# The front of the third routing and twelve batches' choice and scatters, moved into the loop of the channel heads

## The edit

The heads' block gets the router's front: at each batch VectorE finishes the mean and variance of a batch whose sum is complete, GpSimd takes the root, ScalarE normalises, TensorE transposes and multiplies with the router, ScalarE takes the exponential. The loop runs eight steps (one batch) longer. The choice is made in the loop too, for batches 0 to 6 from the third step of batch 9 on, for batches 7 to 11 from the third step of batch 14 on; their slots are given from the second step of batches 11 and 15. GpSimd issues the 48 scatters of batches 0 to 11 in its iterations 13 to 18 (6, 6, 6, 10, 10, 10). The mixture keeps the choice, the slots and the 16 scatters of batches 12 to 15, and the list of tiles. The ranking of the groups takes fewer, wider instructions, and the products with the weights come after the slots. Scratch tiles lie elsewhere.

```diff
+    FIRST, LAST = 7, 12
...
-    def channel_heads():
+    def channel_heads(rt, scattered):
...
+            groups = ((0, FIRST), (FIRST, LAST))
+            count_in = (11, 15)
+            scatters = [(t, i) for t in range(LAST) for i in range(4)]
+            scatter_in = {13: 6, 14: 6, 15: 6, 16: 10, 17: 10, 18: 10}
...
-            block = st.enter_context(nc.Block())
+            block = st.enter_context(nc.Block(no_gpsimd_drain=True))
...
-                for t in range(-AHEAD, N * (NB + 1) + 2):
+                for t in range(-AHEAD, N * (NB + 2) + 2):
...
+                make_before(pool, rt, tri_ready)
...
-                for b in range(NB):
-                    if b >= 2:
-                        pool.wait_ge(st_ready, N * (b - 1))
-                    keys(b)
-                    if b >= 2:
-                        pool.wait_ge(pv_done, C * (b - 1))
-                    queries_side(b)
+                def roots(r):
+                    pool.wait_ge(var_ready, r + 1)
+                    if r >= 2:
+                        pool.wait_ge(r_normed, r - 1)
+                    step(nc.gpsimd.tensor_tensor(rr[:, r % 2, :], vv[:, r % 2, :], neg_half[:, 0:1], ALU.pow))
+                    nc.gpsimd.tensor_scalar(off[:, r % 2, :], mv[:, r, 0:1], rr[:, r % 2, :], -1.0, ALU.mult,
+                                            ALU.mult).then_inc(rooted, 1)
+
+                def scatter(t, i):
+                    if i == 0 and t in (0, FIRST):
+                        pool.wait_ge(placed, 2 if t == 0 else 4)
+                    pool.indirect_dma_start(out=slots_in, in_=xn_wide[:, t, :], in_offset=None,
+                                            out_offset=bass.IndirectOffsetOnAxis(ap=row_in[:, t, i:i + 1], axis=0)
+                                            ).then_inc(scattered, 16)
+
+                step = Chain(pool, pool_own)
+                sent = iter(scatters)
+                for b in range(NB + 3):
+                    if there(b):
+                        if b >= 2:
+                            pool.wait_ge(st_ready, N * (b - 1))
+                        keys(b)
+                        if b >= 2:
+                            pool.wait_ge(pv_done, C * (b - 1))
+                        queries_side(b)
+                    if there(b - 3):
+                        roots(b - 3)
+                    for t, i in itertools.islice(sent, scatter_in.get(b, 0)):
+                        scatter(t, i)
...
+                def logits_taken(b):
+                    if there(b - 3):
+                        pe.wait_ge(l_taken, b - 2)
+                    if b in count_in:
+                        pe.wait_ge(cnt_copied, count_in.index(b) + 1)
+
+                def turn_routed(r):
+                    pe.wait_ge(r_normed, r + 1)
+                    for c in range(C):
+                        last = nc.tensor.transpose(T[:, L + c * P:L + (c + 1) * P], xn[:, r, c * P:(c + 1) * P], ident[:])
+                    last.then_inc(r_turned, 1)
+
+                def logits(r):
+                    pe.wait_ge(rx_ready, r + 1)
+                    for c in range(C):
+                        last = nc.tensor.matmul(T[:, L:L + NE], xT[:, r % 2, c, :], router[:, c, :], start=(c == 0),
+                                                stop=(c == C - 1))
+                    last.then_inc(l_ready, 1)
+
+                def count(g):
+                    chosen = rt["sel"][:, slice(*groups[g])]
+                    n = NE * (groups[g][1] - groups[g][0])
+                    pe.wait_ge(tri_ready, 2)
+                    pe.wait_ge(sel_ready, g + 1)
+                    nc.tensor.matmul(T[:, L + NE:L + NE + n], rt["before"][:], flat(chosen), start=True, stop=True)
+                    nc.tensor.matmul(T[:, L + NE + n:L + NE + 2 * n].rearrange("p (e t) -> p e t", e=NE), ones[:],
+                                     chosen.rearrange("p t e -> p e t"), start=True, stop=True).then_inc(counted, 1)
...
+                    if n == 0 and there(b - 2):
+                        pe.wait_ge(added, b - 1)
+                    if n == 0 and there(b - 3):
+                        logits(b - 3)
+                    if n == 0 and b in count_in:
+                        count(count_in.index(b))
+                    if n == 2:
+                        logits_taken(b)
...
+                    if n == 6 and there(b - 2):
+                        turn_routed(b - 2)
...
+                    if n == 1 and there(b - 3):
+                        act.wait_ge(l_ready, b - 2)
+                        if b in count_in:
+                            act.wait_ge(counted, count_in.index(b) + 1)
+                        nc.scalar.activation(rt["lg"][:, b - 3, :], T[:, L:L + NE], ACT.Exp, scale=-1.0
+                                             ).then_inc(l_taken, 1)
+                    if n == 5 and there(b - 2):
+                        act.wait_ge(rooted, b - 1)
+                        nc.scalar.activation(xn[:, b - 2, :], x[:, b - 2, :], ACT.Identity, bias=off[:, b % 2, :],
+                                             scale=rr[:, b % 2, :]).then_inc(r_normed, 1)
...
+                    if n == 7 and there(b - 2):
+                        act.wait_ge(r_turned, b - 1)
+                        if b >= 4:
+                            act.wait_ge(l_ready, b - 3)
+                        nc.scalar.copy(flat(xT[:, b % 2]), T[:, L:2 * L]).then_inc(rx_ready, 1)
...
+                route_step = Chain(dve, route_own)
+
+                def choosing(g):
+                    yield from bias_scores(route_step, rt, *groups[g])
+                    yield from best_groups(route_step, rt, *groups[g])
+                    yield from choose(3, dve, route_step, rt, *groups[g], sel_ready)
+
+                def placing(g):
+                    n = NE * (groups[g][1] - groups[g][0])
+                    counts = rt["pairs"][:, 0:2 * n]
+                    dve.wait_ge(counted, g + 1)
+                    dve.wait_ge(l_taken, count_in[g] - 2)
+                    nc.vector.tensor_copy(counts, T[:, L + NE:L + NE + 2 * n]).then_inc(cnt_copied, 1)
+                    yield from place_tokens(3, dve, route_step, rt, *groups[g], (cnt_copied, g + 1),
+                                            counts[:, 0:n].rearrange("p (t e) -> p t e", e=NE),
+                                            counts[:, n:2 * n].rearrange("p (e t) -> p e t", e=NE), placed)
+                    yield from share_out(3, route_step, rt, *groups[g])
+
+                routing = {0: iter(()), 1: iter(())}
                 for t, b, n in steps():
                     s = t + AHEAD - 1
                     if n == 0 and there(b - 2):
+                        if there(b - 3):
+                            dve.wait_ge(rx_ready, b - 2)
                         add(b - 2)
                     if n == 1 and there(b - 2):
                         dve.wait_ge(added, b - 1)
-                        nc.vector.bn_stats(stats[:, b - 2, :], x[:, b - 2, :])
+                        nc.vector.bn_stats(stats[:, b - 2, :], x[:, b - 2, :]).then_inc(measured, 1)
+                    if n == 2 and there(b - 2):
+                        dve.wait_ge(measured, 2 * (b - 2) + 1)
+                        nc.vector.bn_aggr(mv[:, b - 2, :], stats[:, b - 2, :]).then_inc(measured, 1)
+                    if n == 3 and there(b - 2):
+                        dve.wait_ge(measured, 2 * (b - 1))
+                        if b >= 4:
+                            dve.wait_ge(rooted, b - 3)
+                        nc.vector.tensor_scalar(vv[:, b % 2, :], mv[:, b - 2, 1:2], LN_EPS, None, ALU.add
+                                                ).then_inc(var_ready, 1)
+                    for g in range(2):
+                        if (b, n) == (groups[g][1] + 2, 2):
+                            dve.wait_ge(l_taken, groups[g][1])
+                            routing[g] = choosing(g)
+                        if (b, n) == (count_in[g], 1):
+                            routing[g] = placing(g)
+                        for _ in range(g + 1):
+                            next(routing[g], None)
+                        if (b, n) == (count_in[g], 0):
+                            for _ in routing[g]:
+                                pass
                     if n == 4 and there(b + 1):
                         put_peaks(b + 1)
                     if n == 6 and there(b - 1):
                         divide(b - 1)
                     if 0 <= s < N * NB:
                         peaks(s)
+                for g in range(2):
+                    for _ in routing[g]:
+                        pass
...
+    def bias_scores(step, rt, t0, t1):
+
+        n, sl = t1 - t0, slice(t0, t1)
+        lg = rt["lg"]
+        step(nc.vector.tensor_scalar(lg[:, sl], lg[:, sl], 1.0, None, ALU.add))
+        step(nc.vector.reciprocal(lg[:, sl], lg[:, sl]))
+        step(nc.vector.tensor_tensor(rt["prob"][:, sl, 0:NE], lg[:, sl],
```

(177 more changed lines are left out.)

74 lines of the change are left out of this document (36 added, 38 removed).

## The program it belongs to

```python
h = layernorm(x)                                  # 16 batches x 128 tokens, D = 256
x = x + tanh(g_xattn[3]) * channel_attention(h, ctx, ctx, gamma)     # 8 heads over the channels
h = layernorm(x)
scores = sigmoid(h @ gate_weight.T)               # 16 experts
biased = scores + expert_bias
# choice: of 4 groups of 4 experts keep the 2 with the largest sum of their best two,
# then the top 4 experts among those
w = 2.5 * chosen scores / their sum
y = sum over chosen e of w[e] * (silu(h @ gate[e].T) * (h @ up[e].T)) @ down[e].T
x = x + tanh(g_ffn[3]) * (y + shared_expert(h))
```

## The kernel as it stood

| what | us |
|---|---|
| median of 3 runs | 1425.04 (1424.06 to 1427.14) |
| the profiled execution's own time | 1426.61 |
| its span in the trace | 1424.8 |
| block of the channel heads ends, mixture begins | 1101 |
| first instruction of the choice on VectorE | 1132.7 |
| first and last scatter to the slots issued | 1161.8, 1242.2 |
| first routed tile's rows scattered back | 1255.1 |
| last tile's rows scattered back | 1382.8 |

### One profiled run, no edit

The page is one execution under the profiler, slowest core; times in us unless marked ns, Lnnn a source line. Parts: engine busy times, 40 slices in busy tenths (PEclk is TensorE's granted clock), DMA queues, the critical chain, the costliest instruction groups (busy, mean ns, idle before and its releaser), DMA issues. The chain is left out here.

```text
span 1424.8 us, 25216 instructions
## 1 busy us (share of the span) xinstructions
PE 1121.9 (79%) x7212; PEld 816.6 (57%) x7213; DVE 767.5 (54%) x2678; ACT 494.8 (35%) x1317; POOL 551.1 (39%) x818
## 2 busy tenths in 40 slices
PE   5367999999999928999777999669997851099970
PEld 4255877767777615666456666245554740088860
DVE  5857472134444436786375454747884382055547
ACT  0254211133333305666521343126664310044430
POOL 4651047513334435555117245111110027645550
PEclk9998699999999958999989999559998675599995
DMA  9599932213333371110002443430000002266647
GB/s 399 156 298 284 340 112 107 96 58 108 108 105 107 91 294 46 61 46 1 2 20 103 118 134 104 163 147 3 1 2 1 1 35 108 103 160 164 163 133 272
DMA packets 92376, 169.36 MB, mean 119 GB/s; under 512 B 11287, under 2 KB 70825, under 8 KB 91305
## 3 DMA queue, kind: packets, MB, share of 16 engines
q1 hardware_dynamic: 72585, 107.63, 25.0%
q0 software_dynamic: 17664, 48.91, 9.5%
q10 hardware_dynamic: 2043, 11.75, 2.0%
HBM read 82.64 MB, written 85.61 MB: 118 GB/s over the span
## 5 line engine op out<-in xcount | busy, mean ns | idle before, releaser
L1799 PE MATMUL bank<-weights,xT 128*128 x832 | 240.6, 412 | 0.2 <-ACT xT L1883 0.2
L1650 POOL DMA_INDIRECT slots_in<-xn_wide,row_in x160 | 155.2, 970 | 186.2 <-DVE xn_wide L1487 138.3
L1656 POOL DMA_INDIRECT slots_out<-weights,y_rows x128 | 122.5, 957 | 126.9 <-DVE y_rows L2022 82.7
L1799 PEld LDWEIGHTS bank<-weights,xT 128*128 128x128 f32 x832 | 142.4, 191 | 24.6 <-issue 0.7
L1883 ACT COPY xT<-bank 128x256 f32<-128x256 f32 x208 | 77.4, 372 | 178.9 <-PE bank L1791 178.7
L1656 POOL DMA_INDIRECT slots_out<-pack,y_rows x80 | 76.5, 956 | 148.4 <-DVE y_rows L2022 140.9
L1999 DVE TENSOR_TENSOR weights<-weights,bank 128x128 f32<-128x128 f32 x128 | 36.8, 287 | 165.4 <-ACT weights L1887 165.4
L1246 PE MATMUL bank<-ctx,weights 32*128 32x256 f32 x512 | 82.9, 444 | 29.1 <-ACT weights L1279 14.1
L1753 PE MATMUL bank<-weights,rows 128*128 128x256 f32 x256 | 76.5, 415 | 33.0 <-DVE x L1983 33.0
L1323 DVE TENSOR_REDUCE weights<-bank 128x2 f32<-128x512 f32 x128 | 84.6, 684 | 29.8 <-PE bank L1246 29.3
L1290 ACT ACTIVATE weights<-bank 128x512 f32<-128x512 f32 x128 | 72.6, 596 | 56.4 <-PE bank L1254 56.4
(11 more groups left out here) (384 smaller groups left out, 2488.6 us busy)
## 6 DMA issues: line engine op xcount, KB each, us to landing
slots_in<-xs_wide SPq DMA_DIRECT2D x16, 2112.0 KB, 19.0
weights<-slots_in SPq DMA_DIRECT2D x96, 132.0 KB, 2.3
xs_wide<-slots_in SPq DMA_DIRECT2D x72, 132.0 KB, 2.1
rows<-slots_out SPq DMA_DIRECT2D x16, 512.0 KB, 3.4
xn_wide<-slots_out SPq DMA_DIRECT2D x16, 512.0 KB, 4.7
weights<-in_l_gu SPq DMA_DIRECT2D x1, 7040.0 KB
pack<-slots_in SPq DMA_DIRECT2D x40, 132.0 KB, 2.1
weights<-in_l_gu ACTq DMA_DIRECT2D x1, 4608.0 KB, 14.3
```

The source lines that it names most:

```text
L1650: pool.indirect_dma_start(out=slots_in, in_=xn_wide[:, t, :], in_offset=None, out_offset=bass.IndirectOffsetOnAxis(ap=row_in[:, t, i:i + 1 ...
L1656: pool.indirect_dma_start(out=slots_out, in_=y[:, n % U, :], in_offset=None, out_offset=bass.IndirectOffsetOnAxis(ap=y_rows[:, n % U:n % U ...
L1799: last = nc.tensor.matmul(out, xT[:, n.c % 2, c, :], flat(gu_w[:, ds(e, 1), c, :]), start=(c == 0), stop=(c == C - 1 and layer != 2))
```

## A guess before measuring

Bounds in turn: TensorE (VectorE close) in the heads' loop, front and choice in the mixture, then GpSimd's scatters alone. 1425 - 100 + 56 = 1381, plus 2 us for late roots: 1383 us, range 1364 to 1404.

## On the chip

Change in run time: -2.9%.

The kernel after takes 1384.56 us (1384.09 to 1385.47, 4 runs) against 1425.72 us before (4 runs): ratio 0.9712, 95% interval 0.9696 to 0.9729, 41.2 us less. The profiled execution took 1384.09 us, its span is 1382.2 us, against 1424.8.

The account below looks back on a forecast made before the run.

Parts of the forecast that it names:

- From the mixture's start to the routed tiles: Mixture: routed tiles can start about 42 us after the block begins instead of 142, minus 100.
- The front at 0.9 us in each batch: Heads' loop: front costs roughly 0.9 us a batch at full clock with hand-overs, 9 us up to batch 12.
- The choice and slots of seven batches: Heads' loop: about 11 us of work overfills VectorE's free 1.5 us a batch, plus 8 us.
- The 48 scatters with keys and roots between them: GpSimd, from near 1080: 48 scatters take 61 us, keys and roots between them some 15 more.
- the scatters set the block's end: Heads' block: the scatters, starting near 1080, set when the block ends, near 1157.
- late roots that stall ScalarE: Allowance of 2 us on top of the sum of 1381, giving 1383 us.
- The block's end: Heads' block ends near 1157 instead of 1101, plus 56 us.
- The tiles and the combination: After the mixture's list of tiles: routed tiles and combination stay as they are.
- The strongest way to the other side: Heads' loop: late roots add 3 to 4 us a batch, block ends past 1205, 1435 us; chance of slower 0.05.

## Afterwards

### Why the prediction was right

The kernel was forecast at 1383 us and took 1384.56. The main cause is the one forecast: in the kernel before, 64 scatters of 1.27 us each ran one behind the other, the last 52 us with every other engine idle, and 48 of them now run under the heads' loop, where GpSimd was busy for 1.6 of 8.7 us. With front (normalised rows and the router's product), choice (of four experts for each token) and slots left in the loop, but all scatters in the mixture, the kernel took 1410.52 us; with 48 of them in the loop it takes 1384.56. So some 26 of the 41 us come from the scatters' place (25.4 if each is set against the kernel before as it ran beside it: 15.8 and 41.2 us less). The front alone in the loop gave 1417.35, about 9 us under the kernel before at 1426.27; choice and slots of twelve batches on top of it gave about 7 more, 1417.35 - 1410.52, a rough figure, as single runs of these two kernels lie up to 4.6 us from their medians. The 9 us include the shorter ranking of the groups and the products with the weights behind the slots, which no run takes apart from the front.

Point by point:

- From the mixture's start to the routed tiles, 42 us instead of 142 were forecast, 100 less. Measured: 43.6 instead of 143.7, 100.1 less. It was right too that the list of tiles (ready at 1199.4), not the scatters (1193.8), would end this stretch. But the forecast's own terms, 15 us for choice and slots of four batches and 22 for list and weighing, make 37 and not 42; the 5 us between them had no named source. Measured, the slots were given 16.5 us after the block began, list and weighing took 26.5, and the load followed 0.6 later. That 42 came so near is in part luck.
- The front at 0.9 us in each batch and 9 us up to where the scatters begin: 1.0 us a batch, 9.71 against 8.70 to 8.74, and 9.5 us up to there with the front alone in the loop (GpSimd starts on batch 13 at 1067.9 instead of 1058.4). Right.
- The choice and slots of seven batches were to cost 8 us in the loop. They cost 12.6: the three batches with them took 13.16, 13.08 and 15.52 us, and 9.71 to 9.72 each in the kernel with the front alone. This term was mis-sized. The work on VectorE was about right: 10.86 + 10.36 + 11.13 - 3 x 7.23 = 10.7 us more against 11 forecast. But VectorE did not first use up its free time: it stood idle for 2.3, 2.7 and 4.4 us in the three batches, against 2.5 in a plain one. TensorE waited 10.7 us for its maxima around there, so the loop lost more than VectorE's extra work. TensorE's clock may be part of it: it was granted 1.00 in the first of the three batches and 0.87 and 0.89 in the next two, where nearly the same matmuls took 10.35 and 10.96 us instead of 8.90. What the clock alone costs was not isolated.
- The 48 scatters with keys and roots between them were to take 76 us: 78.6, from 1086.9 to 1165.4.
- The step that failed is that the scatters set the block's end. The heads' block ended at 1156.4 with seven scatters still to start; the last ended at 1165.4. What held it was the root of batch 15, which GpSimd took at 1151.9, behind ten scatters, 9.5 us after its variance was there; TensorE stood idle for 10.9 us before that batch's transposes. The forecast named late roots that stall ScalarE, but gave them 2 us and did not let them set the block's end. With 21 scatters moved behind the block GpSimd was idle for 0.25 and 0.39 us before the last two roots, waiting for their variances, the mixture began at 1139.5, and the kernel took 1374.75 us: late roots and the scatters around them cost 10 us. In both kernels the mixture begins 4.5 us after the start of the last root.
- So the 54.9 us by which the block ends later are made up otherwise than forecast. With the front alone in the loop it ends at 1121.1, 19.5 us later than before; choice and slots of twelve batches add 18.4, to 1139.5, with the 21 scatters moved behind the block; the late roots add the last 17.0, to 1156.4.
- The block's end was forecast at 1157 and came at 1156.4 because two misses cancelled, which is luck: the scatters began 7 us later than forecast, 4.6 of them from the mis-sized choice, and the block did not wait for their last 9 us.
- The tiles and the combination were to stay as they were. From the first load to the end it is 182.2 us instead of 179.6. Of these 2.6 us 2.0 lie in the combination, 40.95 us from its first load (issued at 1341.25) to the end against 38.98 before (from 1385.82). They stay unexplained; the three test kernels (21 scatters moved, all scatters in the mixture, front alone in the loop) show 181.5 to 183.2 in all, so they go with none of their differences. TensorE's busy time in the routed tiles is the same, 125.1 us.

The strongest way to the other side, every loop batch 3 to 4 us longer through late roots, did not happen: the roots are late by much only where ten scatters stand between two of them (8.7 and 9.5 us behind their variances; behind the first six scatters it was 0.5). A root of one column took 0.55 us; only 2.91 us for 16 columns was to be read before.

### What to carry to other kernels

A queue of equal transfers that one idle-looking engine issues is best started under the stage before, as soon as the first of its inputs are known, even if that stage gets longer: here 55 us more in the heads' block bought 100 us less behind it. But an engine that works in order must not get a block of them ahead of a short step that others wait for: count what stands between two such steps, and put the surplus behind the last one. And when a sum comes out right, look at its intermediate times; here two errors of 7 and 9 us cancelled, and the trace of the kernel after pointed to another 10 us, which moving 21 scatters behind the block then gave.

### What the runs showed of the hardware

**The heads' block ended with seven of GpSimd's scatters still to start.** The other engines began the mixture at 1156.4, while seven more of the block's scatters started, from 1156.9 on. So GpSimd's instruction stream had been through the block's end with them still in its queue. The change opens this block with `no_gpsimd_drain=True`, the kernel before does not; no run has the scatters in the loop without it, so whether the block would then wait is not shown. What let the others go was ScalarE's last step: it ended at 1155.98, 0.42 us before the mixture, and in the three test kernels, which have no scatters behind the last root, it ended 0.42 to 0.43 us before the mixture too. The Trainium skill, "Advanced Engine Details and Errata", section "Engine Queue Depths", gives GPSIMD a queue of 8 on this chip. The seven that were still to start, with one under way, fit in it; no run here shows the limit itself.

**The end of a scatter in the trace is not its landing.** Before, the last scatter ends at 1243.2 and the first load, which waits for all of them, is issued at 1245.24, 2.0 us later; with the front alone in the loop it is 1231.1 and 1233.10, and with all scatters in the mixture 1222.3 and 1224.38, again 2.0 and 2.0. The Trainium skill, "Perfetto Trace Analysis", section "DMA Instruction — SWDGE (GPSIMD)", says that the profiler's end for such an instruction is when the descriptors have been generated, not when the data has moved; the 2.0 us agree.

**A starved TensorE lost its clock inside a busy loop.** The windows of the kernel after in the second of the three batches show it:

```profile
1054.50:1056.00 1.50, 1.50 (x28) 0.62 (x20) 1.39 (x14) 0.82 (x2) 0.00 (x0) 1.00 0.05 11
1056.00:1057.50 1.50, 0.65 (x8) 0.52 (x4) 1.47 (x9) 0.45 (x2) 0.53 (x2) 1.00 0.00 0
1057.50:1059.00 1.50, 0.28 (x4) 0.31 (x8) 1.36 (x4) 0.00 (x0) 0.00 (x0) 1.00 0.00 0
1059.00:1061.00 2.00, 2.00 (x24) 1.25 (x19) 0.92 (x3) 1.00 (x3) 0.81 (x2) 0.66 0.00 0
1061.00:1065.00 4.00, 3.78 (x40) 2.45 (x44) 3.15 (x7) 2.15 (x5) 0.00 (x0) 0.74 0.00 0
```

VectorE was busy throughout with the choice, TensorE waited for its maxima and was busy for 0.93 of 3 us; then its granted clock fell from 1.00 to a mean of 0.66 and 0.74, so for part of these stretches it ran at the lower of its two levels, 1.2 instead of 2.4 GHz. The Trainium skill, "TensorE: Matmul & The Clock Gate", section "What's actually happening", says that the clock is gated by how busy the engine has been recently; the trace agrees.
